# A graph-attention block on one core: weight preparation rearranged, idle products added at both ends, instruction orders of both ends changed

## What was changed

The order of the middle (`period`) is the same on all engines. In the prologue: `a_out` is loaded as one row and spread over the partitions by a product into PSUM (`mix`), where it was a broadcast load into SBUF; `W_heads` comes in halves on two queues; `a_heads` and `a_out` come on ScalarE's queue; the splits of `W_out`, `w1` and `w2` are cut into pieces that are called from the openings; two heads of `a_heads` are spread before the first transposes and two behind them. On TensorE, 8 calls of `fill_start` and 12 of `fill_end` make two products each that nothing reads. The calls in `opening` and `closing` of all engines stand in another order.

```diff
-        a_out_b = sb("a_out_b", [2 * O])
+        a_out_row = sb("a_out_row", [2 * O])
...
         def _(sp):
             sp.dma_start(x_sb[:, 0, :, :], x_pairs[0]).then_inc(x_in[0], 16)
-            sp.dma_start(a_row[0:1, :], a_heads.rearrange("(u h) c -> u (h c)", u=1)).then_inc(a_in, 16)
             for k in range(KC):
-                sp.dma_start(wh_raw[:, k, :].rearrange("p (h o) -> p h o", h=H),
-                             W_heads[:, k * P:(k + 1) * P, :].rearrange("h p o -> p h o")).then_inc(wh_in, 16)
+                sp.dma_start(wh_heads(0, k), W_half(0, k)).then_inc(wh_in[0], 16)
             sp.dma_start(wo_raw[:, :, :], W_out.rearrange("(c p) o -> p c o", p=P)).then_inc(wo_in, 16)
-            sp.dma_start(a_out_b[:, :], a_out.rearrange("(u c) -> u c", u=1).to_broadcast([P, 2 * O])).then_inc(wo_in, 16)
...
+            def spread_a_out():
+                pe.wait_ge(a_out_in, 16)
+                pe.matmul(mix, ones[0:1, :], a_out_row[0:1, :], start=True, stop=True).then_inc(a_out_spread, 1)
+            def fill_start(n):
+                pe.wait_ge(ones_set, 1)
+                keep_busy(2)
+            def fill_end(n):
+                pe.wait_ge(wh_set, count(5, PAIRS - 1, 5))
+                for _ in range(2):
+                    pe.matmul(wh_ps[:, 0, 0:N], ones[:, :], ones[:, :], start=True, stop=True)
...
             pe.wait_ge(a_in, 16)
-            spread_a(range(0, H))
+            spread_a(range(0, 2))
             pe.wait_ge(ident_set, 1)
             transpose_h(0)
-            keep_busy(5)
+            spread_a(range(2, H))
             def opening():
+                spread_a_out()
+                fill_start(0)
                 project(0, 0, 0)
                 project(0, 0, 1)
                 project(0, 0, 2)
                 project(0, 1, 0)
                 project(0, 1, 1)
+                project(0, 1, 2)
                 spread_f2(0, 0)
-                project(0, 1, 2)
+                transpose_h(1)
+                fill_start(1)
                 spread_f2(0, 1)
-                transpose_h(1)
+                fill_start(2)
+                fill_start(3)
...
             def closing():
...
+                fill_end(1)
+                fill_end(2)
                 feed_forward2(PAIRS - 2)
                 transpose_prob2(PAIRS - 1)
                 attend2(PAIRS - 1)
+                fill_end(3)
+                fill_end(4)
+                fill_end(5)
+                fill_end(6)
+                fill_end(7)
                 transpose_o(PAIRS - 1)
+                fill_end(8)
                 feed_forward1(PAIRS - 1)
+                fill_end(9)
+                fill_end(10)
                 feed_forward2(PAIRS - 1)
+                fill_end(11)
...
         def _(act):
...
-            act.wait_ge(wo_in, 32)
-            act.copy(wo_hi[:, :, 0:O], wo_raw[:, :, :]).then_inc(wo_hi_set, 1)
...
+            def split_wo_hi(half):
+                act.wait_ge(wo_in, 16)
+                c = slice(half * HC // 2, (half + 1) * HC // 2)
+                act.copy(wo_hi[:, c, 0:O], wo_raw[:, c, :]).then_inc(wo_hi_set, 1)
...
         def _(dve):
...
             def project_a_out(chunks):
                 if 0 in chunks:
-                    dve.wait_ge(wo_in, 32)
+                    dve.wait_ge(wo_in, 16)
+                    dve.wait_ge(a_out_spread, 1)
                 for c in chunks:
                     for half in range(2):
                         project_a(c * 2 + half, woa[:, c, half:half + 1], wo_raw[:, c, :],
-                                  a_out_b[:, half * O:(half + 1) * O]).then_inc(woa_set, 1)
+                                  mix[:, half * O:(half + 1) * O]).then_inc(woa_set, 1)
             def opening():
+                copy_first_projection(0)
                 project_a_out(range(0, 2))
-                copy_first_projection(0)
-                project_a_out(range(2, 4))
                 statistics1(1)
...
         def _(pool):
...
-            pool.wait_ge(wa_lo_set, 1)
-            pool.wait_ge(wo_hi_set, 1)
-            pool.tensor_tensor(wo_lo[:, :, 0:O], wo_raw[:, :, :], wo_hi[:, :, 0:O].bitcast(F32),
-                               ALU.subtract).then_inc(wo_lo_set, 1)
+            def split_wo_lo(part):
+                pool.wait_ge(wo_hi_set, part // 2 + 1)
+                c = slice(part * 2, part * 2 + 2)
+                pool.tensor_tensor(wo_lo[:, c, 0:O], wo_raw[:, c, :], wo_hi[:, c, 0:O].bitcast(F32),
+                                   ALU.subtract).then_inc(wo_lo_set, 1)
```

More of the change, by code:

```diff
@@ L159, in gat_block, with wh_heads, W_half @@
         hT_bank = wh_ps[:, 0, :]
+        def wh_heads(half, k):
+            return wh_raw[:, k, half * 2 * O:(half + 1) * 2 * O].rearrange("p (h o) -> p h o", h=2)
+        def W_half(half, k):
+            return W_heads[2 * half:2 * half + 2, k * P:(k + 1) * P, :].rearrange("h p o -> p h o")
         def halves(bank):
@@ L166, in gat_block @@
         adj_in = sem("adj_in")
-        wh_in = sem("wh_in")
+        wh_in = [sem("wh_in_low"), sem("wh_in_high")]
+        a_out_in = sem("a_out_in")
+        a_out_spread = sem("a_out_spread")
         wo_in = sem("wo_in")
@@ L541, in opening @@
                 project(1, 1, 0)
+                fill_start(4)
+                fill_start(5)
+                fill_start(6)
                 project(1, 1, 1)
                 transpose_prob(0, 0)
+                project(1, 1, 2)
+                transpose_h(2)
+                spread_f2(1, 0)
                 transpose_prob(0, 1)
-                project(1, 1, 2)
-                spread_f2(1, 0)
-                transpose_h(2)
                 attend(0, 0)
@@ L560, in opening @@
                 spread_f2(2, 0)
-                project(3, 0, 0)
                 attend(1, 0)
                 project_out(0, 1)
+                project(3, 0, 0)
                 project(3, 0, 1)
                 transpose_prob(1, 1)
+                spread_g(0)
                 project(3, 0, 2)
-                spread_g(0)
+                attend(1, 1)
+                transpose_prob(2, 0)
                 project(3, 1, 0)
+                spread_f2(2, 1)
+                transpose_prob2(0)
                 project(3, 1, 1)
[L570 to L573, removed]
+                fill_start(7)
+                attend2(0)
                 spread_f2(3, 0)
+                transpose_h(4)
                 project(3, 1, 2)
-                transpose_h(4)
+                attend(2, 0)
                 project_out(1, 0)
-                attend2(0)
+                transpose_o(0)
                 project(4, 0, 0)
+                project_out(1, 1)
+                feed_forward1(0)
+                transpose_prob(2, 1)
+                spread_g(1)
                 project(4, 0, 1)
                 project(4, 0, 2)
[L582 to L587, removed]
+                spread_f2(3, 1)
+                feed_forward2(0)
+                transpose_prob(3, 0)
+                transpose_prob2(1)
                 attend(2, 1)
-                transpose_prob(3, 0)
-                spread_f2(3, 1)
+                attend2(1)
                 project(4, 1, 0)
-                feed_forward2(0)
-                transpose_prob2(1)
                 project(4, 1, 1)
                 project(4, 1, 2)
-                attend2(1)
                 project_out(2, 0)
+                attend(3, 0)
                 spread_f2(4, 0)
                 transpose_o(1)
-                attend(3, 0)
                 transpose_h(5)
@@ L620, in opening @@
                 transpose_o(2)
+                transpose_h(6)
                 attend(4, 0)
@@ L705, in closing @@
                 feed_forward1(PAIRS - 3)
+                spread_g(PAIRS - 2)
+                fill_end(0)
+                attend(PAIRS - 1, 1)
+                feed_forward2(PAIRS - 3)
                 transpose_prob2(PAIRS - 2)
-                attend(PAIRS - 1, 1)
                 project_out(PAIRS - 1, 0)
-                feed_forward2(PAIRS - 3)
                 attend2(PAIRS - 2)
@@ L731, in h_hi, with split_w12_hi @@
                 act.activation(hT_hi[:, :, :].rearrange("p k t -> p (k t)"), hT_bank, ACT.Relu).then_inc(hT_hi_set, 1)
-            act.wait_ge(wh_in, 16 * KC)
+            act.dma_start(a_row[0:1, :], a_heads.rearrange("(u h) c -> u (h c)", u=1)).then_inc(a_in, 16)
+            for k in range(KC):
+                act.dma_start(wh_heads(1, k), W_half(1, k)).then_inc(wh_in[1], 16)
+            act.dma_start(a_out_row[0:1, :], a_out.rearrange("(u c) -> u c", u=1)).then_inc(a_out_in, 16)
+            act.wait_ge(wh_in[0], 16 * KC)
             for g in range(G):
                 c = slice(g * GW, min((g + 1) * GW, H * O))
-                act.copy(wh_hi[:, :, c], wh_raw[:, :, c]).then_inc(wh_hi_set, 1)
                 if g == 1:
                     h_hi(0)
-            act.wait_ge(wo_in, 32)
-            act.copy(wo_hi[:, :, 0:O], wo_raw[:, :, :]).then_inc(wo_hi_set, 1)
-            act.wait_ge(w12_in, 32)
```

(197 more changed lines are left out.)

320 lines of the change are left out of this document (142 added, 178 removed).

## What the kernel has to compute

```python
def _gat_heads(x, adj, W, a):
    O = W.shape[-1]
    Wh = jnp.einsum('bnf,hfo->bhno', x, W)
    f1 = jnp.einsum('bhno,ho->bhn', Wh, a[:, :O])
    f2 = jnp.einsum('bhno,ho->bhn', Wh, a[:, O:])
    e = f1[:, :, :, None] + f2[:, :, None, :]
    e = jnp.where(e > 0, e, LEAKY_ALPHA * e)
    e = jnp.where(adj[None, None] > 0, e, NEG_INF)
    attn = jax.nn.softmax(e, axis=-1)
    return jnp.einsum('bhnm,bhmo->bhno', attn, Wh)
...
h = jnp.maximum(_layernorm(x, axis=-1), 0.0)
h = jax.nn.elu(_gat_heads(h, adj, W_heads, a_heads))      # 4 heads of 256
h = jnp.transpose(h, (0, 2, 1, 3)).reshape(B, N, -1)
out = jax.nn.elu(_gat_heads(h, adj, W_out[None], a_out[None])[:, 0])
ffn = jnp.maximum(out @ w1 + b1, 0.0) @ w2 + b2
y = ffn + out
x = x + (y - mu) / jnp.sqrt(var + LN_EPS) * ln_gamma + ln_beta
```

## Baseline

| what | value |
|---|---|
| median of 3 runs | 751.23 us (751.22 to 751.49) |
| profiled execution, its own time | 751.22 us |
| span of its trace | 749.2 us |
| TensorE (PE) busy | 720.2 us, 96% |
| VectorE (DVE) busy | 571.6 us, 76% |
| ScalarE (ACT) busy | 581.2 us, 78% |
| GpSimd (POOL) busy | 223.1 us, 30% |
| mean granted TensorE clock | 0.982 of full speed |
| chain that ended last | PE 95%, DVE 2%, ACT 1%, issue 1% |

### One profiled run, no edit

How to read it: one execution, slowest core, us unless ns; L and a number is a source line. 1 busy time by engine, 2 the same in 40 slices (tenths; PEclk the granted TensorE clock), 3 DMA queues, 4 the chain that set the end, 5 groups by cost and what they waited for, 6 DMA issues and landing times.

```text
span 749.2 us, 16754 instructions
## 1 busy us (share of the span) xinstructions
PE 720.2 (96%) x5532; PEld 706.0 (94%) x5532; DVE 571.6 (76%) x1797; ACT 581.2 (78%) x1670; POOL 223.1 (30%) x270
## 2 busy tenths in 40 slices
PE   8699999999999999999999999999999999999973
PEld 5599999999999999999999999999999999999962
DVE  5765798878887777878777777877778787678765
ACT  3478887888787888878888888888888878898831
POOL 4241223332312323331232332223233222233123
PEclk9699999999999999999999999999999999999997
DMA  6100001111111011111101111100111111001011
GB/s 207 57 15 29 15 15 43 45 43 44 43 33 34 23 43 44 44 44 39 33 15 45 43 43 44 43 29 16 44 43 45 43 44 43 16 2 30 15 42 43
DMA packets 29832, 29.60 MB, mean 40 GB/s; under 512 B 1969, under 2 KB 29617, under 8 KB 29745
## 3 DMA queue, kind: packets, MB, share of 16 engines
q1 hardware_dynamic: 29746, 28.52, 12.5%
HBM read 20.13 MB, written 8.39 MB: 38 GB/s over the span
## 4 chain that ended last, share of the span: by engine, by line
PE 95%; DVE 2%; ACT 1%; issue 1%; DMA 0%; POOLq 0%; SPq 0%; DVEq 0%; ACTq 0%; POOL 0%
PE at_ps L437 15%; PE wh_ps L360 8%; PE mix_ps L360 8%; PE mix_ps L365 8%; PE wh_ps L361 8%; PE wh_ps L365 8%; PE mix_ps L361 8%; PE ffn_ps L360 4%; PE ffn_ps L361 4%; PE ffn_ps L365 4%; PE sc_ps L408 4%; PE ffn_ps L471 4%; PE sc_ps L426 4%; PE wh_ps L375 2%; PE ffn_ps L480 2%; PE mix_ps L418 1%
## 5 line engine op out<-in xcount | busy, mean ns | idle before, releaser
L1608 POOL TENSOR_TENSOR prob<-prob,pinv 128x512 f32<-128x512 f32 x64 | 70.7, 1105 | 266.2 <-DVE pinv L1125 266.2
L360 PE MATMUL wh_ps<-wh_hi,hT_hi 128*128 128x344 f32 x384 | 132.3, 347 | 7.3 <-DVE wh L1104 5.8
L360 PE MATMUL mix_ps<-wo_hi,hc_hi 128*128 128x258 f32 x512 | 131.7, 294 | 0.0
L361 PE MATMUL mix_ps<-wo_lo,hc_hi 128*128 128x258 f32 x512 | 125.2, 282 | 0.0
L437 PE MATMUL at_ps<-probT,wh 128*128 128x128 f32 x1024 | 124.9, 275 | 0.0
L361 PE MATMUL wh_ps<-wh_lo,hT_hi 128*128 128x344 f32 x384 | 124.0, 325 | 0.0
L437 PEld LDWEIGHTS at_ps<-probT,wh 128*128 128x128 f32 x1024 | 119.7, 192 | 0.0
L762 ACT ACTIVATE prob<-score,nshift 128x128 f32<-128x128 f32 x256 | 99.7, 397 | 0.0
L360 PEld LDWEIGHTS mix_ps<-wo_hi,hc_hi 128*128 128x128 f32 x512 | 96.9, 189 | 0.8
L361 PEld LDWEIGHTS mix_ps<-wo_lo,hc_hi 128*128 128x128 f32 x512 | 96.7, 189 | 0.8
L365 PE MATMUL wh_ps<-wh_hi,hT_lo 128*128 128x344 f32 x384 | 93.4, 324 | 0.0
(11 more groups left out here) (98 smaller groups left out, 1710.8 us busy)
## 6 DMA issues: line engine op xcount, KB each, us to landing
x_sb<-in_x SPq DMA_DIRECT2D x32, 256.0 KB, 2.8
xr<-in_x SPq DMA_DIRECT2D x32, 256.0 KB, 2.9
out<-out_sb SPq DMA_DIRECT2D x32, 256.0 KB, 2.2
wh_raw<-in_L_gnn_W_heads SPq DMA_DIRECT2D x2, 512.0 KB, 5.7
wo_raw<-in_L_gnn_W_out SPq DMA_DIRECT2D x1, 1024.0 KB, 7.3
w_raw<-in_L_gnn_w SPq DMA_DIRECT2D x2, 256.0 KB, 7.1
a_out_b<-in_L_gnn_a_out SPq DMA_DIRECT2D x1, 256.0 KB, 8.9
b_b<-in_L_gnn_b SPq DMA_DIRECT2D x1, 128.0 KB, 4.4
```

What stands on the lines that cost most here:

```text
L360: pe.matmul(dst, w_hi[c], m_hi[c], start=(c == 0), stop=False)
L361: pe.matmul(dst, w_hi[c], m_lo[c], start=False, stop=False)
L1608: pool.tensor_tensor(prob[:, b, :, :], prob[:, b, :, :], pinv[:, b, :].rearrange("p (h m) -> p h m", m=1).to_broadcast([P, H, N]), ALU.mul ...
```

## Expected

TensorE was taken to bound the kernel, with gains only at its two ends: 5.5 + 2.5 + 2 + 2 - 1 = 11 us, so 740 us, range 733 to 746 us.

## Measured

Change in run time: -1.8%.

The changed kernel takes 738.11 us (median of 4 runs, 737.44 to 738.27); the kernel before took 751.31 us beside it (751.22 to 751.49). The ratio is 0.9822 with a 95% interval of 0.9805 to 0.9839: 13.2 us faster. The span of the traced execution fell from 749.2 to 736.3 us.

A forecast was written before the change was run, and what follows sets the result against it.

The forecast's parts named there:

- nothing in the middle: Between 40 and 690 us TensorE never pauses and its order stays, so only losses at the two ends can be won.
- the clock at the end: At the end the clock was 0.83 and 0.66; full speed saves 2.7 us, of which added products win 2 us.
- the stall at the start: VectorE's 4.35 us product beside GpSimd's subtraction delays a copy TensorE idles 5.77 us for; ending this wins 5.5 us.
- three cures: Vector read from PSUM, subtraction in pieces, copy put first: each was said to end the stall at the start.
- The rest of the start: After the stall the clock was 0.70 and 0.66; of 4.4 us at stake, idle products and missing stall win 2.5 us.
- 1 us was charged for all idle products together: 40 added products make 9.8 us of TensorE work, nearly all where it idled; cost counted as 1 us.
- The new order of the closing: At the end, drawing the last pair's stages forward wins 2 us of idle time.
- 9 us of idle time: TensorE's idle time in the 20 us at the end, of which the new order was to win 2 us.

## Review

### Why the prediction was right, and where its terms were off

The forecast was 740 us, in a range of 733 to 746; 738.11 us came. It named the places rightly: nothing in the middle, one stall and its sequel at the start, the clock at the end. Its terms add up differently. They are measured here by a mark that both kernels share, ScalarE's 13th exponential of attention scores (at 165.55 us before, at 156.06 us after); what a kernel reaches it earlier by is called its lead. From there to the 64th all kernels take the same 545.5 us.

**The main cause, the stall at the start: forecast 5.5 us, measured 5.8.** VectorE's first product of W_out with a_out took 4.35 us beside a 4.16 us subtraction of GpSimd, where its like take 0.41 us (the forecast's 0.34 us is their distance from start to start), and TensorE idled 5.77 us for the copy behind it. With a_out moved from SBUF to PSUM, in place of five idle products, and all else as before, the product took 0.42 us beside the same subtraction, the lead was 5.76 us, and the kernel took 745.62 us against 751.03 (a ratio of 0.9930, 0.9906 to 0.9954, so 3.5 to 7.1 us). So what held VectorE was two SBUF operands against GpSimd's subtraction, not late data. The Trainium skill, page "SBUF — State Buffer", section "SBUF: two separate sides", states that a VectorE instruction with two SBUF inputs shares a port pair with a GpSimd instruction that reads SBUF, and that the first to start keeps it for its whole length. This case agrees: the held instruction began 0.09 us behind the subtraction and ended 0.28 us behind it. Two operands are not the only case: in the changed kernel a 128x16 cast with one SBUF input took 0.63 us and not 0.17, and ended 0.03 us behind a piece of the subtraction. Of the 5.8 us, 4.5 us are the wait itself (5.77 to 1.28 us); most of the rest is pace, since the products behind the wait came 0.16 us apart and no longer 0.29.

The forecast counted three cures as alike. By the lead two of them nearly are, but they work differently. With only the copy moved ahead of the product the lead was 5.28 us, yet VectorE was still held for 3.94 us, TensorE waited 4.15 us for its next call, and the kernel took 746.87 us, an interval (0.9935 to 0.9965) that overlaps that of a_out in PSUM. The third, the subtraction in pieces, was not run alone.

**The rest of the start: forecast 2.5 us of clock through the idle products and the missing stall; measured 5.3 us, and not through the idle products.** Without the idle products of the opening the lead was 11.09 us, so 5.3 us come on top of the stall's 5.8. Two things are in them. The waits behind the stall were put at nothing: in the kernel before TensorE waits 0.54, 1.68 and 1.51 us more there, with a_out in PSUM it waits as long again, and from 10 to 40 us it is idle for 9.5 us before, 5.0 us with a_out in PSUM and 1.6 us in the changed kernel without idle products. And the granted clock of these 30 us was 0.77, 0.89 and 1.00; busy time times what is missing to 1.00 gives, as an estimate, 4.7, 2.8 and 0 us. Idle time and clock together would make 6.4 us for a_out in PSUM and 6.2 us for the rest, somewhat over the leads of 5.8 and 5.3; the first products, which ran longer at a slow pace that the granted clock does not show, are the likely difference. So the clock did come back, with more than the 2.5 us forecast, as the waits went. The idle products were not needed for it: without them the granted clock was 1.00 as well, and the kernel took 736.80 us. They cost 1.3 us of time (1.60 us of lead), where 1 us was charged for all idle products together.

What removed those waits is argued and not shown by a run of its own. The loads on two queues are not it: with the old loads the kernel took 738.24 us. The traces point at VectorE's new order. In the longest of the three waits TensorE waits for the second pair's normalized input; the old list has that call behind the masks of the first pair, and it began at 24.93 us with a_out in PSUM, while the new list has it ahead of the masks, and it began at 19.86 us without the idle products. The split pieces and TensorE's own order changed along with it and were not run apart.

**The clock at the end: forecast 2 us, measured 2.9.** Without the idle products of the closing the granted clock fell to 0.59 and 0.50, near or at the lower level of 1.2 GHz, behind waits of 2.2 to 2.4 us, and the last stage was 2.95 us longer. In the old order 22 such products made it 2.89 us shorter in the trace, and the time 2.2 us. These are net of what the products cost. The Trainium skill, page "TensorE: Matmul & The Clock Gate", section "Part 1: The HAM clock gate (the "warmup" mystery)", states that this clock is a gate that activity opens; the rows agree, 0.59 and 0.50 without the products and 1.00 with them.

**The new order of the closing: forecast 2 us, measured 0.5.** The mis-sized term: 9 us of idle time were taken as something that order could fill. With idle products in both, the granted clock at 1.00, the last stage takes 35.27 us in the old order and 34.75 in the new. Behind the last attention each stage of the pair waits for the one ahead of it, and in the new order too TensorE waits 1.0 to 1.5 us for VectorE ahead of each of the last three groups of feed-forward products.

In sum, 5.8 + 5.3 - 1.6 + 2.9 + 0.5 = 12.9 us, the difference of the spans. The 5.3 is itself a difference, so that the sum closes proves nothing of its parts. The forecast's 11 us came near by luck: it had 3 us too little at the start, 1 us too little for the clock at the end, 1.5 us too much for the order there, and charged 0.6 us too little for the added products.

### What to carry to other kernels

Where VectorE shows an instruction many times as long as its like, look for a GpSimd instruction that ends just ahead of it. Putting one operand in PSUM cured it here without a change of order; moving the waiter ahead left VectorE held, and the next call waited 4.15 us. Behind a stall look for the waits that follow it: here they, and the clock lost with them, were worth 5.3 us to the stall's 5.8. Idle products paid at the end, where TensorE waited 2.2 to 2.4 us at a time with short real work between; at the start, where the longest wait without them was 1.0 us, they only took time. So each group is worth a run without it.

### What the runs showed of the hardware

The granted clock of a stretch does not show everything at the start. In the changed kernel it reads 1.00 from 10 to 20 us, yet the projection's steps come 0.29 us apart until about 19.2 us and 0.16 us apart after it, with the same 128x344 products:

```profile
10.00:20.00 10.00, 10.00 (x30) 7.41 (x29) 8.84 (x38) 2.97 (x5) 5.79 (x6) 1.00 0.49 146
```

```profile
18.62 0.49 PE L367 MATMUL wh_ps<-wh_hi,hT_hi 128*128 128x344 f32 x1
18.91 0.49 PE L368 MATMUL wh_ps<-wh_lo,hT_hi 128*128 128x344 f32 x1
...
19.71 0.32 PE L368 MATMUL wh_ps<-wh_lo,hT_hi 128*128 128x344 f32 x1
19.87 0.32 PE L367 MATMUL wh_ps<-wh_hi,hT_hi 128*128 128x344 f32 x1
```

So the pace is read from the distance of like products. At 0.16 us from the first projection on, these 4.7 us of steps would take 2.6, so about 2 us are still lost there (an estimate from the two distances). In the kernel before the fast pace began at about 15.5 us. TensorE had been busy without a gap since 1 us in both.

Part of the difference is scatter: with idle products at its end only, and so with the same start, the kernel before reached the fast pace at about 14.4 us. With a_out in PSUM and five idle products fewer it came at about 16.6 us. In the four traces with the new start it came between 18.3 and 19.4 us, with and without the idle products of the opening. So the later rise belongs to the new start; which part of it is the cause is open, and no run was made on it.
